# Moving the second layer's bias from TensorE products to adds on GpSimd (cross attention and a quantized feed-forward, 8 cores)

## The chip, the cores and the metric

One Trainium2 chip, one program on 8 of its cores, each with 1024 of the 8192 rows. The metric is the device time in microseconds of the slowest core; lower is better. Engines are named PE (TensorE), DVE (VectorE), ACT (ScalarE), POOL (GpSimd) and SP (SyncE, which here issues all transfers).

## The reference, cut to what matters

```python
x = x + xattn(layernorm(x), ctx, mask, Wq, bq, Wk, bk, Wv, bv, Wo, bo)   # B,S,E = 4,2048,512; 77 keys
x = x + ffn(layernorm(x), w_fc, b_fc, w_proj, b_proj)                    # hidden 2048
def lowprec_linear(x, w, b):      # x and w in blocks of 32: one exponent, 3 bits of mantissa
    return einsum('bsk,nk->bsn', block_quant(x), block_quant(w)) + b
def ffn(x): return lowprec_linear(gelu(lowprec_linear(x, w_fc, b_fc)), w_proj, b_proj)
```

The bias in question is `b_proj`, 512 numbers that are added to every row of the result.

## The kernel before, in words

A core holds its rows as 8 tiles of 128 rows by 512 columns (two groups of four; tile T is `x1[g][:, t, :]`). All engines run lists written out by hand, and semaphores tie them together.

**Quantizing.** DVE walks through `STREAM`: four jobs for `w_fc` ("wfc"), four for `w_proj` ("wp"), four pairs of normalized row tiles ("x"), eight tiles of the hidden layer ("hid"). Each job is a maximum over blocks of 32 (`block_max`, a reduction, L1228), an exponent step (`block_middle`, L1250, on DVE from the maximum), and a sum (`block_sum`, L1264, with two inputs in SBUF: the values and the broadcast exponents). For jobs that are turned by a transfer and aren't "hid", DVE also takes the rounding constant away again (`block_pairs` L1276, `block_less` L1290, a bf16 subtraction of two SBUF tensors). SP then transposes the bf16 result by transfers into `wpT`, `xqT` or `hqT` (`turn`: L330, L334, L343). A slot of the ring `q_mid`/`q_val` (3 deep) is written again only once the transposes of the job three places back have landed; DVE waits for that in `block_middle`.

**Attention and the second norm.** ACT seeds a PSUM bank with the input tile (`attn_seed` reads `xin`), PE adds the attention to it (`attend`), ACT writes the new residual to `x1` (`attn_out`). POOL computes the tiny per-row terms of the second norm: `minus_mean2` for tiles 0, 1 and 4 to 7, and `inverse_root2(n)` for a pair of tiles (L485 or L489, L494, L499, each on 128x2). ACT normalizes (`normalize`, L683) and signals `xn_done`.

**Feed-forward.** `fc(T, u)` on PE makes half of a tile's hidden values, ACT applies the gelu (L703), DVE quantizes, a transfer turns it, and `proj(T, u)` multiplies with `wpT` in four quarters. Before `proj(T, 0)` ACT puts the residual `x1`, divided by `UNSCALE`, into the PSUM bank (`proj_seed`, L671), and PE adds the bias by one product of constant rows (`unscale_rows`) with `bias_rows` (L1029). After the last quarter ACT reads the bank into `x1` (`projected`, L710) and SP stores the tile.

**The biases.** Both biases are split into three bf16 parts on POOL (`cut_bias`, L507 and L510), and `bias_to_rows` writes each part as one row of `bias_rows`: per part one transfer for `b_fc` and one for `b_proj` (L354). These six stand in SP's list ahead of `load_weights(6)` and `(7)` (1 MB each, for wp 2 and 3), the copy of `b_fc` to all rows (1 MB, L386), and the first transposes (wp 0). The copy to all rows serves the tiles in `SEEDED`, whose first-layer bias ACT puts into the bank (L690).

**POOL's list** from the second norm on: `minus_mean2(0)`, the three `cut_bias`, `minus_mean2(1)`, `inverse_root2(0)`, `mask_bias(1)` (L427), `scores_masked(1)` (L452), `inverse_root2(1)`, `alive(1)`, `minus_mean2(4)`, `(5)`, `inverse_root2(2)`, `minus_mean2(6)`, `(7)`, `inverse_root2(3)`, `sums_split(0)`, `sums_split(1)` (L459 and L461, 32x512, for column sums of `w_proj`; PE needs both in `proj(0, 3)`).

Of the kernel before, what the change touches and what calls it, by code (L numbers as in the profile page):

```python
# [6 lines left out]
ALU = mybir.AluOpType  # L7
# [7 lines left out]
P = 128  # L15
E = 512
# [34 lines left out]
BIAS_COLS = HC + KC  # L51
# [101 lines left out]
def xattn_ffn(nc, x, mask, ctxT, WkT, WqN, WvT, WoT, bq, bk, bv, bo, w_fc, b_fc, w_proj, b_proj, out):  # L153
    with ExitStack() as ctx:
        def sb(name, shape, dt):
            return ctx.enter_context(nc.sbuf_tensor(name, shape, dt))
# [4 lines left out]
        def sem(name):  # L161
            return ctx.enter_context(nc.semaphore(name))
# [10 lines left out]
        bias_rest = sb("bias_rest", [P, BIAS_COLS], F32)  # L173
        bias_part = sb("bias_part", [P, PARTS, BIAS_COLS], BF16)
        bias_rows = sb("bias_rows", [P, HID + E], BF16)
# [59 lines left out]
        bfc = w_in[:, 0, :]  # L235
        squared = ctx_in.rearrange("p c k -> p (c k)").bitcast(BF16)[:, 0:E]
# [16 lines left out]
        bk_in, bq_in, bv_in, bo_loaded, bias_in, bias_rep_in = (  # L253
            sem(n) for n in ("bk_in", "bq_in", "bv_in", "bo_loaded", "bias_in", "bias_rep_in"))
# [40 lines left out]
        def tile_of(T):  # L295
            return T // TILES, T % TILES
# [7 lines left out]
        def _(sp):  # L304
# [46 lines left out]
            def bias_to_rows(r):  # L351

                for first, n, left in ((0, HC, 0), (HC, KC, HID)):
                    sp.dma_start(bias_rows[r:r + 1, left:left + n * P].rearrange("o (p c) -> o p c", c=n),  # L354
                                 bias_part[:, r, first:first + n]).then_inc(bias_in, 16)
# [19 lines left out]
            sp.dma_start(bias_rest[:, 0:HC], b_fc.rearrange("(p c) -> p c", c=HC)).then_inc(rest_in, 16)  # L375
            sp.dma_start(bias_rest[:, HC:BIAS_COLS], b_proj.rearrange("(p c) -> p c", c=KC)).then_inc(rest_in, 16)
# [9 lines left out]
            sp.dma_start(bfc[:, :], b_fc.rearrange("(a n) -> a n", a=1).broadcast_to([P, HID])).then_inc(bias_rep_in, 16)  # L386
            turn(("wp", 0))
# [34 lines left out]
        def _(pool):  # L422
# [77 lines left out]

            def cut_bias(n):

                if n == 0:
                    pool.wait_ge(rest_in, 2 * 16)
                else:
                    pool.wait_ge(rest_less, n)
                nc.gpsimd.tensor_copy(bias_part[:, n, :], bias_rest[:, :]).then_inc(part_cut, 1)  # L507
                if n + 1 < PARTS:
                    pool.wait_ge(part_cut, n + 1)
                    nc.gpsimd.tensor_tensor(bias_rest[:, :], bias_rest[:, :], bias_part[:, n, :], ALU.subtract)\  # L510
                        .then_inc(rest_less, 1)
# [32 lines left out]
            alive(1)  # L544
            minus_mean2(4)
            minus_mean2(5)
            inverse_root2(2)
            minus_mean2(6)
            minus_mean2(7)
            inverse_root2(3)  # L550
            sums_split(0)
            sums_split(1)
        @block.scalar
        def _(act):
# [109 lines left out]
            def proj_seed(T):  # L664

                g, t = tile_of(T)
                if T < 2:
                    act.wait_ge(av_out, ALL_TILES)
                else:
                    act.wait_ge(proj_out, T - 1)  # L670
                nc.scalar.activation(proj_banks[T % 2][:, :], x1[g][:, t, :], ACT.Copy, scale=1.0 / UNSCALE)\  # L671
                    .then_inc(proj_seeded, 1)
# [178 lines left out]
        def _(pe):  # L851
# [148 lines left out]
            def fc(T, u):  # L1000
# [3 lines left out]
                if T == 0:  # L1004
                    pe.wait_ge(bias_in, 2 * PARTS * 16)
# [17 lines left out]
            def proj(T, u):  # L1023

                bank = proj_banks[T % 2]
                if u == 0:

                    pe.wait_ge(proj_seeded, T + 1)
                    nc.tensor.matmul(bank[:, :], unscale_rows[:, :], bias_rows[:, HID:HID + E], start=False,  # L1029
                                     stop=False, skip_group_check=True)  # L1030
# [495 lines left out]
```

## Time and profile before

| what | value |
|---|---|
| times of the kernel before | 149.3 and 151.86 us, median 150.58 us |
| the profiled execution | 148.06 us, its span on the slowest core 146.3 us |
| spans of the eight cores | 146.3, 145.2, 146.0, 144.4, 143.9, 144.5, 145.8, 144.2 us |
| mean granted clock of PE | 0.975 to 0.988 |
| busy on core 0 | PE 88%, PEld 50%, DVE 72%, ACT 57%, POOL 24% |
| chain that ended last | PE 28%, DVE 24%, issue 11%, DMA 11%, SPq 10%, ACT 9%, POOL 5% |

The span runs from the first to the last instruction; 1.76 us of the execution lie outside it. Times within the trace are microseconds from the start of the span. "DVE busy" is an average over the span: the first third of it waits for loads, the last tenth has no work for DVE. SPq is SP's queue of transfer issues. PEld is the loading of weights into PE, beside its products.

### The profile page before, as it was taken

The page shows a single profiled execution, that of the slowest core. Times are in us where ns is not written, and L with a number is a line of the kernel's source. Part 1 is how long each engine was busy: PE and PEld are TensorE (multiplying, and loading weights), DVE is VectorE, ACT ScalarE, POOL GpSimd, SP SyncE. Part 2 cuts the span into 40 slices and gives each one's busy share as a digit, 9 for nine tenths or more (in the row PEclk, how much of TensorE's full clock was granted, in tenths as well). Part 3 has the DMA queues.
Part 4 walks back from the last instruction along what each step waited for, and adds up shares of the span by engine and source line. Part 5 has one row for each costly group of instructions (what it writes and reads, how often), then busy time and mean ns, then how long its engine had stood idle before and what let it go on. Part 6 is the DMA issues. An engine that isn't in the chain of part 4 may idle for free.

```text
span 146.3 us, 2203 instructions; the slowest of 8 cores (143.9 to 146.3 us)
## 1 busy us (share of the span) xinstructions
PE 128.5 (88%) x756; PEld 73.2 (50%) x756; DVE 104.9 (72%) x136; ACT 83.3 (57%) x162; POOL 35.7 (24%) x66
## 2 busy tenths in 40 slices
PE   5999999699999954999997998997999998869690
PEld 1348898597466853755433433342444443333240
DVE  1490338529989996966999999999999997950000
ACT  7106326106579816897695999899149457223011
POOL 7400002904233693800027011371400000000000
PEclk9999999999999998799999999999999999999999
DMA  4999999999896129998062845357309359969712
GB/s 143 190 297 311 379 232 308 331 341 233 275 338 235 27 40 266 291 302 178 19 86 45 165 92 102 62 86 143 72 18 197 146 105 184 114 139 208 191 50 93
DMA packets 37508, 25.72 MB, mean 176 GB/s; under 512 B 30891, under 2 KB 31275, under 8 KB 36728
## 3 DMA queue, kind: packets, MB, share of 16 engines
q1 hardware_dynamic: 37496, 25.57, 71.2%
q8 instruction: 6, 0.10, 0.4%
q14 instruction: 6, 0.05, 0.2%
HBM read 16.38 MB, written 2.10 MB: 126 GB/s over the span
## 4 chain that ended last, share of the span: by engine, by line
PE 28%; DVE 24%; issue 11%; DMA 11%; SPq 10%; ACT 9%; POOL 5%; DVEq 1%; POOLq 0%; ACTq 0%
DVE q_val L1264 9%; DVE q_top L1228 9%; SPq L330 8%; PE fc_ps L987 7%; PE fc_ps L932 7%; DMA hqT<-q_val 6%; DMA wpT<-q_val 3%; PE attn_ps L951 3%; ACT hid L703 3%; PE attn_ps L1035 2%; PE fc_ps L919 2%; DMA xqT<-q_val 2%; POOL keysT L435 2%; DVE q_val L1290 2%; ACT fc_ps L690 1%
## 5 line engine op out<-in xcount | busy, mean ns | idle before, releaser
L1019 PE MATMUL fc_ps<-wfcT,xqT 128*128 128x512 bf16 x128 | 31.1, 379 | 0.9 <-ACT fc_ps L690 0.9
L1019 PEld LDWEIGHTS fc_ps<-wfcT,xqT 128*128 128x128 bf16 x128 | 12.3, 98 | 15.9 <-ACT fc_ps L690 1.9
L1264 DVE SCALAR_TENSOR_TENSOR q_val<-w_in,q_mid 128x1024 bf16<-128x1024 f32 (+1 forms) x14 | 19.0, 1373 | 0.1
L1264 DVE SCALAR_TENSOR_TENSOR q_val<-hid,q_mid 128x1024 bf16<-128x1024 f32 (+1 forms) x12 | 18.4, 1576 | 0.0
L1228 DVE TENSOR_REDUCE q_top<-hid 128x64 f32<-128x2048 f32 x8 | 18.1, 2279 | 0.1
L1035 PE MATMUL attn_ps<-wpT,hqT 128*128 128x512 bf16 x64 | 15.1, 379 | 3.4 <-DMA hqT<-q_val 3.4
L1228 DVE TENSOR_REDUCE q_top<-w_in 128x64 f32<-128x2048 f32 x7 | 16.0, 2280 | 2.7 <-DMA w_in<-in_w_fc 2.7
L703 ACT ACTIVATE hid<-fc_ps 128x1024 f32<-128x1024 f32 x16 | 15.9, 1012 | 2.6 <-DVE q_val L1264 2.6
L1035 PE MATMUL proj_ps<-wpT,hqT 128*128 128x512 bf16 x64 | 15.6, 379 | 0.8 <-DMA hqT<-q_val 0.8
L987 PE MATMUL fc_ps<-identb 128*128 128x512 bf16 x51 | 14.6, 428 | 1.8 <-DVE identb L1359 1.8
L1035 PEld LDWEIGHTS attn_ps<-wpT,hqT 128*128 128x128 bf16 x64 | 6.0, 98 | 11.6 <-DMA hqT<-q_val 3.0
L597 ACT ACTIVATE wfcT<-turn_ps 128x512 bf16<-128x512 f32 x16 | 9.0, 594 | 4.5 <-PE turn_ps L893 4.5
L1035 PEld LDWEIGHTS proj_ps<-wpT,hqT 128*128 128x128 bf16 x64 | 6.1, 98 | 8.2 <-issue 1.3
L1300 DVE BATCH_NORM_STATS2 bn<-xin 128x6 f32<-128x512 f32 x8 | 5.2, 682 | 6.0 <-DMA xin<-in_x 6.0
L683 ACT ACTIVATE xn<-x,shift,rstd 128x512 f32<-128x512 f32 x8 | 6.2, 804 | 5.7 <-POOL shift L499 5.7
L987 PEld LDWEIGHTS fc_ps<-identb 128*128 128x128 bf16 x51 | 5.2, 108 | 8.4 <-issue 3.4
L951 PE MATMUL attn_ps<-keysT,hid 128*128 128x77 f32 x64 | 7.6, 275 | 1.2 <-POOL keysT L435 1.2
L951 PEld LDWEIGHTS attn_ps<-keysT,hid 128*128 128x128 f32 x64 | 7.5, 192 | 2.0 <-issue 1.7
L690 ACT ACTIVATE fc_ps<-w_in 128x1024 f32<-128x1024 f32 x8 | 8.1, 1027 | 0.2
L889 PE MATMUL turn_ps<-identb,q_val 128*128 128x128 bf16 x72 | 7.9, 239 | 0.4 <-issue 0.3
L893 PE MATMUL turn_ps<-q_away,spans 128*128 128x128 bf16 x72 | 7.7, 235 | 0.0
L1290 DVE TENSOR_TENSOR q_val<-q_val,q_pair 128x1024 bf16<-128x1024 bf16 (+2 forms) x11 | 7.3, 688 | 0.3
(123 smaller groups left out, 204.6 us busy)
## 6 DMA issues: line engine op xcount, KB each, us to landing
w_in<-in_w_fc SPq DMA_DIRECT2D x16, 256.0 KB, 13.0
w_in<-in_w_proj SPq DMA_DIRECT2D x4, 1024.0 KB, 13.1
out<-x SPq DMA_DIRECT2D x8, 256.0 KB, 2.7
hid<-in_WkT SPq DMA_DIRECT2D x1, 1024.0 KB, 8.9
x<-in_WqN SPq DMA_DIRECT2D x1, 1024.0 KB, 11.6
xin<-in_x SPq DMA_DIRECT2D x2, 512.0 KB, 12.8
x<-in_WvT SPq DMA_DIRECT2D x1, 1024.0 KB, 16.0
hqT<-in_WoT SPq DMA_DIRECT2D x1, 1024.0 KB, 17.3
```

What stands on the lines that cost most here:

```text
L330: sp.dma_start_transpose(wpT[:, n * KC:(n + 1) * KC, r * P:(r + 1) * P], q_val[:, i % Q_RING, r * E:(r + 1) * E]).then_inc(done, 16)
L597: nc.scalar.activation(dst, src, ACT.Copy).then_inc(turned_out, 1)
L690: nc.scalar.activation(fc_ps[u][:, :], bfc[:, u * HALF:(u + 1) * HALF], ACT.Copy, scale=1.0 / UNSCALE)\
L703: nc.scalar.activation(hid[T % HID_RING][:, u * blocks:(u + 1) * blocks, :], fc_ps[u][:, :].rearrange("p (b j) -> p b j", j=BLK), ACT.Gelu ...
L932: mm = nc.tensor.matmul(bank[:, 0:S2], left, right, start=(c == 0), stop=(c == KC - 1))
L951: mm = nc.tensor.matmul(attn_ps[:, t * S2:(t + 1) * S2], xT[g][:, t, c, :], keysT[:, c, :], start=(c == 0), stop=(c == KC - 1))
L987: nc.tensor.matmul(warm_bank, identb[:, :], identb[:, :].rearrange("p (o n) -> p o n", o=1).broadcast_to([P, E // P, P]), start=True, stop ...
L1019: mm = nc.tensor.matmul(bank, xqT[:, T, c, :], wfcT[:, c, cols], start=False, stop=(c == KC - 1), skip_group_check=T in SEEDED)
L1035: mm = nc.tensor.matmul(bank[:, :], hqT[:, T % HQT_RING, c, :], wpT[:, c, :], start=False, stop=False, skip_group_check=True)
L1228: nc.vector.tensor_reduce(q_top[:, i % 2, 0:blocks_of(job)], src, AX.X, ALU.max, apply_absolute_value=True).then_inc(q_max, 1)
L1264: nc.vector.scalar_tensor_tensor(out=q_val[:, i % Q_RING, b.start * BLK:b.stop * BLK].rearrange("p (b j) -> p b j", j=BLK), in0=src, scala ...
L1290: nc.vector.tensor_tensor(values, values, pair, ALU.subtract).then_inc(q_less, 1)
```

## The change

`b_proj` no longer goes through the split, the rows and PE. A new transfer copies it to all 128 rows (`bproj_rep`, 128x512 f32, 256 KB, into the first tile of `xin[0]`, free once `attn_seed(0)` has read it), behind the copy of `b_fc` and ahead of the first transposes on SP. POOL adds it to each residual tile (`bias_to_residual(T)`), after the tile has been normalized, and `proj_seed(T)` on ACT waits for that add. The eight products L1029 are gone. The split and its tiles shrink to `b_fc` alone (16 instead of 20 columns, `bias_rows` 2048 instead of 2560 wide), with one load and three row transfers fewer. In POOL's list the adds of tiles 0 to 2 stand behind `alive(1)`, that of tile 3 behind `inverse_root2(2)`, of tiles 4 and 5 behind `sums_split(0)`, of tiles 6 and 7 at the end.

```diff
--- before.py
+++ after.py
@@ -48,7 +48,6 @@
 ATTN_SCALE = 1.0 / float(np.sqrt(np.float32(E)))
 
 PARTS = 3
-BIAS_COLS = HC + KC
 FIRST = WIDE // BLK - KC
 HALF_ROWS = WIDE // BLK
 
@@ -170,9 +169,9 @@
         minus_mean = sb("minus_mean", [P, 1], F32)
         wfcT = sb("wfcT", [P, KC, HID], BF16)
         wpT = sb("wpT", [P, HC, E], BF16)
-        bias_rest = sb("bias_rest", [P, BIAS_COLS], F32)
-        bias_part = sb("bias_part", [P, PARTS, BIAS_COLS], BF16)
-        bias_rows = sb("bias_rows", [P, HID + E], BF16)
+        bias_rest = sb("bias_rest", [P, HC], F32)
+        bias_part = sb("bias_part", [P, PARTS, HC], BF16)
+        bias_rows = sb("bias_rows", [P, HID], BF16)
         unscale_rows = sb("unscale_rows", [P, P], BF16)
         bo_rep = sb("bo_rep", [P, E], F32)
         bk_col = sb("bk_col", [P, KC], F32)
@@ -233,6 +232,7 @@
 
         sums_raw = bo_rep
         bfc = w_in[:, 0, :]
+        bproj_rep = xin[0][:, 0, :]
         squared = ctx_in.rearrange("p c k -> p (c k)").bitcast(BF16)[:, 0:E]
         wk = xT[1].rearrange("p t c r -> p (t c r)").rearrange("p (c f) -> p c f", c=KC)
         wq = x1[0].rearrange("p t e -> p (t e)").rearrange("p (c f) -> p c f", c=KC)
@@ -250,8 +250,8 @@
 
         ident_step, ident_ready, const_ready, mean_ready = (
             sem(n) for n in ("ident_step", "ident_ready", "const_ready", "mean_ready"))
-        bk_in, bq_in, bv_in, bo_loaded, bias_in, bias_rep_in = (
-            sem(n) for n in ("bk_in", "bq_in", "bv_in", "bo_loaded", "bias_in", "bias_rep_in"))
+        bk_in, bq_in, bv_in, bo_loaded, bias_in, bias_rep_in, bproj_in, bias_added = (
+            sem(n) for n in ("bk_in", "bq_in", "bv_in", "bo_loaded", "bias_in", "bias_rep_in", "bproj_in", "bias_added"))
         ctx_loaded, wk_loaded, wq_loaded, wv_loaded, wo_loaded = (
             sem(f"{n}_loaded") for n in ("ctx", "wk", "wq", "wv", "wo"))
         w_loaded = [sem(f"w_loaded{i}") for i in range(W_RING)]
@@ -350,9 +350,8 @@
 
             def bias_to_rows(r):
 
-                for first, n, left in ((0, HC, 0), (HC, KC, HID)):
-                    sp.dma_start(bias_rows[r:r + 1, left:left + n * P].rearrange("o (p c) -> o p c", c=n),
-                                 bias_part[:, r, first:first + n]).then_inc(bias_in, 16)
+                sp.dma_start(bias_rows[r:r + 1, :].rearrange("o (p c) -> o p c", c=HC), bias_part[:, r, :])\
+                    .then_inc(bias_in, 16)
 
             load_weights(0)
             sp.dma_start(ctx_in[:, :, :], ctxT).then_inc(ctx_loaded, 16)
@@ -372,8 +371,7 @@
             sp.dma_start(bo_rep[0:S2, :], bo.rearrange("(a n) -> a n", a=1).broadcast_to([S2, E])).then_inc(bo_loaded, 16)
             load_weights(3)
             load_weights(4)
-            sp.dma_start(bias_rest[:, 0:HC], b_fc.rearrange("(p c) -> p c", c=HC)).then_inc(rest_in, 16)
-            sp.dma_start(bias_rest[:, HC:BIAS_COLS], b_proj.rearrange("(p c) -> p c", c=KC)).then_inc(rest_in, 16)
+            sp.dma_start(bias_rest[:, :], b_fc.rearrange("(p c) -> p c", c=HC)).then_inc(rest_in, 16)
             load_weights(5)
             sp.dma_start(mask_in[1][:, :], mask_g[1]).then_inc(mask_loaded[1], 16)
             for r in range(PARTS):
@@ -384,6 +382,8 @@
             load_weights(7)
             sp.wait_ge(q_sum, sums_through(W_JOBS[W_RING]))
             sp.dma_start(bfc[:, :], b_fc.rearrange("(a n) -> a n", a=1).broadcast_to([P, HID])).then_inc(bias_rep_in, 16)
+            sp.wait_ge(av_seeded, 1)
+            sp.dma_start(bproj_rep[:, :], b_proj.rearrange("(a n) -> a n", a=1).broadcast_to([P, E])).then_inc(bproj_in, 16)
             turn(("wp", 0))
             turn(("wp", 1), 0)
             turn(("wp", 1), 1)
@@ -498,10 +498,19 @@
                     pool.wait_ge(nmean2_step, max(MEAN_ORDER.index(T) for T in (2 * n, 2 * n + 1)) + 1)
                 nc.gpsimd.tensor_tensor(shift2[:, r], nmean2[:, r], rstd2[:, r], ALU.mult).then_inc(ln2_ready, 1)
 
+            def bias_to_residual(T):
+
+                g, t = tile_of(T)
+                pool.wait_ge(xn_done, T + 1)
+                if T == 0:
+                    pool.wait_ge(bproj_in, 16)
+                nc.gpsimd.tensor_tensor(x1[g][:, t, :], x1[g][:, t, :], bproj_rep[:, :], ALU.add).then_inc(bias_added, 1)
+                pool.wait_ge(bias_added, T + 1)
+
             def cut_bias(n):
 
                 if n == 0:
-                    pool.wait_ge(rest_in, 2 * 16)
+                    pool.wait_ge(rest_in, 16)
                 else:
                     pool.wait_ge(rest_less, n)
                 nc.gpsimd.tensor_copy(bias_part[:, n, :], bias_rest[:, :]).then_inc(part_cut, 1)
@@ -542,14 +551,22 @@
             scores_masked(1)
             inverse_root2(1)
             alive(1)
+            bias_to_residual(0)
+            bias_to_residual(1)
+            bias_to_residual(2)
             minus_mean2(4)
             minus_mean2(5)
             inverse_root2(2)
+            bias_to_residual(3)
             minus_mean2(6)
             minus_mean2(7)
             inverse_root2(3)
             sums_split(0)
+            bias_to_residual(4)
+            bias_to_residual(5)
             sums_split(1)
+            bias_to_residual(6)
+            bias_to_residual(7)
         @block.scalar
         def _(act):
             def job_away(kind, n):
@@ -668,6 +685,7 @@
                     act.wait_ge(av_out, ALL_TILES)
                 else:
                     act.wait_ge(proj_out, T - 1)
+                act.wait_ge(bias_added, T + 1)
                 nc.scalar.activation(proj_banks[T % 2][:, :], x1[g][:, t, :], ACT.Copy, scale=1.0 / UNSCALE)\
                     .then_inc(proj_seeded, 1)
 
@@ -1002,7 +1020,7 @@
                 if u == 0:
                     wait_turned(("x", T // 2), T % 2)
                 if T == 0:
-                    pe.wait_ge(bias_in, 2 * PARTS * 16)
+                    pe.wait_ge(bias_in, PARTS * 16)
                     pe.wait_ge(unscale_ready, 1)
                     pe.wait_ge(job_out, len(JOBS))
                     pe.wait_ge(turned_out, unit_done(("wfc", 2 * u + 1), WIDE // E - 1))
@@ -1026,8 +1044,6 @@
                 if u == 0:
 
                     pe.wait_ge(proj_seeded, T + 1)
-                    nc.tensor.matmul(bank[:, :], unscale_rows[:, :], bias_rows[:, HID:HID + E], start=False,
-                                     stop=False, skip_group_check=True)
                 if T < 2:
                     wait_turned(("wp", u), WIDE // E - 1)
                 wait_turned(("hid", T), u)
```

## Rows read from the trace of the kernel before

**Rows 1.** Stretches, core 0: length, busy PE, PEld, DVE, ACT, POOL; clock, DMA.

```profile
72.50:84.00 11.50, 10.70 (x47) 4.61 (x45) 11.50 (x12) 9.66 (x19) 3.96 (x9) 1.00 0.58 98
...
105.00:124.00 19.00, 18.66 (x90) 8.38 (x88) 18.09 (x16) 11.19 (x18) 0.01 (x1) 1.00 0.59 123
```

**Rows 2.** Chain that ended last, core 0: start, duration, what.

```profile
126.74 3.35 DVE q_val L1264 x2
...
132.72 4.87 DMA hqT<-q_val
```

**Rows 3.** The bias products of the second layer, and the work behind the last.

```profile
L1029 PE MATMUL attn_ps<-bias_rows,unscale_rows x4: 379/379/379, 101.2 to 136.7; 128*128 128x512 bf16 x4
...
137.64 1.90 PE L1035 MATMUL attn_ps<-wpT,hqT 128*128 128x512 bf16 x8 [0.58 <-DMA hqT<-q_val]
```

**Rows 4.** SP's queue on core 0; last, the page's issue-to-landing of one copy.

```profile
46.72 4.65 SPq L354 DMA_DIRECT2D bias_rows<-bias_part  x6
51.41 1.14 SPq L317 DMA_DIRECT2D w_in<-in_w_proj  x2
52.71 0.39 SPq L386 DMA_DIRECT2D w_in<-in_b_fc  x1
54.40 20.60 SPq L330 DMA_TRANSPOSE wpT<-q_val  x8
...
w_in<-in_b_fc SPq DMA_DIRECT2D x1, 1024.0 KB, 13.7
```

**Rows 5.** A wait of DVE on core 0, from its timeline.

```profile
68.54 0.18 DVE L1250 TENSOR_SCALAR q_mid<-q_top 128x32 int32<-128x32 int32 x1 [1.31 <-DMA wpT<-q_val]
```

**Rows 6.** POOL on core 0, groups by shape: busy, mean ns, idle before.

```profile
L461 POOL TENSOR_TENSOR wp_sums<-bo_rep,wp_sums 32x512 bf16<-32x512 f32 x2 | 2.3, 1154 | 0.2
```

**Rows 7.** Core 1, timelines of POOL and DVE: POOL starts first.

```profile
25.99 0.79 POOL L427 TENSOR_TENSOR mask_in<-mask_in,key_bias 128x308 f32<-128x308 f32 x1
26.12 2.81 DVE L1264 SCALAR_TENSOR_TENSOR q_val<-w_in,q_mid 128x2048 bf16<-128x2048 f32 x1
```

**Rows 8.** Core 1: POOL starts while DVE runs two sums back to back.

```profile
75.48 2.28 DVE L1264 SCALAR_TENSOR_TENSOR q_val<-hid,q_mid 128x2048 bf16<-128x2048 f32 x1
75.94 1.87 POOL L485 TENSOR_TENSOR var<-sumsq,consts 128x2 f32<-128x2 f32 x1 [2.01 <-ACT ctx_in L661]
...
77.68 1.22 DVE L1264 SCALAR_TENSOR_TENSOR q_val<-w_in,q_mid 128x1024 bf16<-128x1024 f32 x1
```

**Rows 9.** Core 0: a reduction of DVE beside an add of POOL.

```profile
32.44 2.27 DVE L1228 TENSOR_REDUCE q_top<-w_in 128x64 f32<-128x2048 f32 x1
32.60 0.84 POOL L452 TENSOR_TENSOR sc<-sc,mask_in 128x308 f32<-128x308 f32 x1 [3.40 <-DVE sc L1311]
```

**Rows 10.** Core 0: what ends on POOL just ahead of the new adds.

```profile
77.37 2.16 POOL L499 TENSOR_TENSOR shift<-nmean,rstd 128x2 f32<-128x2 f32 x1
...
98.01 1.15 POOL L461 TENSOR_TENSOR wp_sums<-bo_rep,wp_sums 32x512 bf16<-32x512 f32 x1
...
103.85 1.16 POOL L461 TENSOR_TENSOR wp_sums<-bo_rep,wp_sums 32x512 bf16<-32x512 f32 x1
```

**Rows 11.** Core 0: DVE at those places.

```profile
80.66 1.22 DVE L1264 SCALAR_TENSOR_TENSOR q_val<-w_in,q_mid 128x1024 bf16<-128x1024 f32 x1
...
97.69 1.22 DVE L1228 TENSOR_REDUCE q_top<-xn 128x32 f32<-128x1024 f32 x1 [0.22 <-ACT xn L683]
...
99.35 1.22 DVE L1264 SCALAR_TENSOR_TENSOR q_val<-xn,q_mid 128x1024 bf16<-128x1024 f32 x1
...
105.60 0.35 DVE L1250 TENSOR_SCALAR q_mid<-q_top 128x128 int32<-128x128 int32 x2
```

**Rows 12.** POOL and ACT on core 0 at the first adds' end.

```profile
72.72 0.19 POOL L477 TENSOR_TENSOR centre<-sum,consts 128x1 f32<-128x1 f32 x1 [10.51 <-ACT x L651]
...
79.56 1.52 ACT L683 ACTIVATE xn<-x,shift,rstd 128x512 f32<-128x512 f32 x2 [1.59 <-POOL shift L499]
```

**Rows 13.** Core 1: the wait that is 0.22 us on core 0.

```profile
97.91 1.22 DVE L1228 TENSOR_REDUCE q_top<-xn 128x32 f32<-128x1024 f32 x1 [1.62 <-ACT xn L683]
```

## The prediction

> **What bounds the kernel now.** The page's averages (PE 88%, DVE 72%) mislead, so I read by stretch. From 72.5 to 84 us DVE is busy 11.50 of 11.50 us, from 105 to 124 it is busy 18.09 of 19.00 [rows 1]. PE looks as full there (18.66 of 19.00), but the chain that ended last says who leads: it runs through DVE's sums up to 130 us, then through the transpose of the hidden tile (4.87 us), and only then to PE [rows 2]. PE's last block of products had waited for that transpose [rows 3]. So from about 72 us to the end a microsecond taken from DVE is a microsecond of the kernel, and one of PE is worth little. Between 84 and 97 us ACT and PE are nearly level with DVE: at 97.69 DVE waits 0.22 us for ACT's normalized tile on core 0 [rows 11]. Delays of DVE before that point can be partly absorbed, later ones can't.
>
> **PE: eight products removed.** One takes at most 379 ns by its own row, and in a dense block eight products take 1.90 us, 0.24 us each [rows 3]. Eight are 1.9 us. The last stands ahead of a block that had waited 0.58 us for its transpose [rows 3], so it is worth nothing; the others lie in the stretches in which DVE leads. I take 0.2 us for all, with 0 and 1.9 as ends. If DVE's lead were gone, the 1.9 would count.
>
> **The small transfers.** Six row transfers hold SP for 4.65 us from 46.72; three would take about half, 2.3 us. The loads for wp 2 and 3 are issued at 51.41, then the copy of `b_fc` at 52.71, which waits for DVE's sum of wp 0 and so can't move; the first transposes are issued from 54.40 on [rows 4]. One load therefore enters the queue some 2.3 us sooner. The new copy is issued in the gap between 53.10 (52.71 + 0.39) and 54.40: its issue costs SP nothing, and its wait for `av_seeded` was met long before. Its bytes do cost: the 1 MB copy took 13.7 us to land behind two loads of 1 MB [rows 4], 4.6 us a MB at most, so 256 KB are up to 1.1 us ahead of the first transposes. The net is 1.2 us sooner (2.3 - 1.1), bounds 2.3 sooner and 1.1 later. DVE waits 1.31 us for those transposes at 68.54 on core 0 [rows 5], so up to 1.2 us of that wait goes. The smaller casts, the narrower memset and the shorter wait of `fc(0)` lie well ahead of their users: nothing.
>
> **When the adds can run.** With 13.7 us for the copy of `b_fc` from 52.71 and 1.1 more, the new copy lands at 67.5 at the latest, less the head start at 65. Three adds must then pass before `minus_mean2(4)`, which POOL starts at 72.72 after 10.51 us of idling [rows 12]. Three at about 1.25 us end near 69 to 71.5. That cover holds by 1.2 us at worst; if it fails, squares, normalization and everything behind on ACT slip by as much. `inverse_root2(2)`, `minus_mean2(6)` and `sums_split(1)` have other work or idle time ahead of them, and no `proj_seed` comes sooner than its add (tile 0's at 84). No wait on ACT bites.
>
> **What an add costs.** No row shows a 128x512 add. Near ones: 128x308 in 0.79 us [rows 7], 32x512 in 1154 ns [rows 6]. The second has the same row length, and by length alone the first gives 1.31 us; I take 1.2. This time is POOL's own and it has room. The price is what it does to DVE. When POOL starts first, a DVE sum with two SBUF inputs stands still: started at 26.12, 0.13 us behind an add of 0.79 us, the 2048-wide sum takes 2.81 us instead of 2.29 [rows 7], 0.52 us lost; cores 3 and 5 show the same pair. It is thus held until some 0.1 us before the add ends. When DVE is first, POOL waits: `var`, a 0.2 us piece, started at 75.94 in a sum and ended at 77.81, 0.05 us after the sum's end at 77.76, although the next sum had been issued back to back at 77.68 [rows 8]. So a waiting POOL instruction slips in at the handover. For two elements that costs DVE nothing; a 512-wide add that slips in should hold the next sum for 0.95 us. Beside a reduction neither suffers: 2.27 and 0.84 us, their usual lengths [rows 9]. So: 0 us for an add under a reduction, up to 0.95 us for any other. I take the upper end wherever the neighbour on DVE is a sum.
>
> What the row shows, both engines holding each other off in turn and not slowing each other, is also a rule of the Trainium skill (SBUF — State Buffer, Who interferes with whom): the pair of ports that the two engines share is one exclusive lock, held for a whole instruction, and issue order decides who waits. The trace agrees (2.81 against 2.29 us). Taken strictly it makes nearly every add outside a reduction cost its full length; that is the second rival's case.
>
> **The sum, by place.** *Adds 0 to 3.* DVE's list at 65 to 72 us is one short reduction among sums, and at 79.5, where POOL's `shift` ends (77.37 + 2.16) [rows 10], it has sums (80.66 and neighbours) [rows 11]. Three of the four are charged: 2.85 us. Against that stand 1.2 us of the transpose wait and 0.2 us of the wait at 97.69. Besides, `shift` took 2.16 us because a sum of DVE held it off, and ACT idled 1.59 us for it [rows 10, 12]; with DVE later those small pieces fall under its reductions and ACT may come sooner. I take 0.5 us for this, bounds 0 and 1.6. Net +0.95. *Adds 4 and 5.* They follow `sums_split(0)` at 99.16 (98.01 + 1.15) and meet the pair step and the sum at 99.35 and the subtraction behind [rows 10, 11]: 1.8 us. *Adds 6 and 7.* From 105.0 (103.85 + 1.16) on; the first meets `q_mid` at 105.60 (held until 106.2, 0.6 us), the second the sum behind it (0.95): 1.55 us. All three places together are 4.3 us, less 0.2 for PE: **+4.1 us**. On the profiled execution, 148.06, that is 152.2 us, 2.8% more. This execution lies below both timed runs; the median shown, 150.58, is the mean of two values 1.7% apart. I put the sum on 149.3, the middle of the three executions: 153.4 us.
>
> **The rivals.**
> *DVE isn't held (not slower).* The adds fall under reductions and waits, or DVE goes first at each handover. For it: reductions are a third of DVE's work, and the wait for ACT near 97 us, 0.22 on core 0 [rows 11], is 1.6 us on core 1 [rows 13] and longer than on core 0 on five more, so a delayed DVE has room there. Against it: the handover of rows 8. Decided by how many adds find a sum next: with two or fewer it is about +1.9 for them, less 1.2 for the transpose wait, 0.2 PE, 0.5 `shift`: 0, so 149.3 us.
> *Every add pays.* 8 times 0.95 = 7.6 us, nothing absorbed: 156.9 us. For it: POOL waits in front of each handover. Against: the waits named above.
> *PE bound after all.* If the removed products count in full (1.9) with the earlier transposes (1.2) and DVE is never held: 146.2 us. Against: rows 2 and 3.
> *The copy is late (slower by another way).* If SP's head start brings nothing, the first transposes come 1.1 us later instead of 1.2 sooner, 2.3 worse than in the sum: 155.7 us. For it: the queue is busy from 53 on, and the copy of `b_fc`, ahead of it, can't move. It decides from the point where the new copy lands past 68.9 us, since three adds then reach past 72.72. That the change doesn't remove what it says is excluded by the diff: L1029 is the only product that reads that row.
>
> **How the numbers follow.** Forecast case (+2.5 to +5.5 us): 0.50. Not held (-1 to +2.5): 0.25. Every add pays: 0.10. Late copy: 0.08. PE bound: 0.07. Two per cent, about what a measurement can tell from no change, is 3.0 us of 150.58. Slower by more: 0.41 of the forecast case, plus 0.10 and 0.08, is 0.59; within: the 0.09 of it below +3.0 and 0.25 are 0.34; faster by more: 0.07. The range leaves out most of the PE case and the top of the "every add" case: 149.3 + 0.4 = 149.7 below, 149.3 + 7.2 = 156.5 above. The likeliest case's own range is 151.8 to 154.8.
>
> **What would show it.** Right: sums, `q_mid` or subtractions of DVE stretched by up to 0.95 us beside POOL's new adds, 3.5 to 5 us in all from 65 us on; the adds 1.2 us or longer, the stretched ones after a DVE sum's end; the wait at 68.54 shorter; `minus_mean2(4)` at its old distance from `attn_out(5)`; the last product block still behind its transpose. Wrong: DVE's instructions at their old lengths beside the adds; adds mostly under L1228; ACT idle before L671; a gap on DVE that grows as much as the held sums cost, so that delays cancel.

## The result and the profile after

The changed kernel is slower: median 153.66 us of 11 runs (152.06 to 159.63), against 151.46 us for the kernel before on the same chip (10 runs, 148.59 to 153.71). The ratio is 1.0252, 95% interval 1.0168 to 1.0335, or 3.8 us of about 149 (2.5 to 5.0). The ratio leaves out the runs in which the chip clocked some cores down, the medians don't; the profiled execution (155.83 us) is one of those, and so the traces are compared on core 4, whose clock was undisturbed (0.989 after, 0.988 before): its span went from 143.9 to 148.6 us, +4.7.

First the new operation. The page, which is of core 0, has it in one group (operands, shapes, count, then busy and mean ns, then idle before):

```profile
L507 POOL TENSOR_TENSOR x<-x,xin 128x512 f32<-128x512 f32 x8 | 11.1, 1393 | 0.6 <-ACT xn L701 0.2
```

POOL's timeline on core 4 (start, duration) shows when the adds run and what stands around them:

```profile
63.10 5.09 POOL L507 TENSOR_TENSOR x<-x,xin 128x512 f32<-128x512 f32 x3 [1.39 <-DMA xin<-in_b_proj]
72.29 0.19 POOL L477 TENSOR_TENSOR centre<-sum,consts 128x1 f32<-128x1 f32 x1 [4.10 <-ACT x L668]
...
76.86 0.20 POOL L499 TENSOR_TENSOR shift<-nmean,rstd 128x2 f32<-128x2 f32 x1
77.01 1.27 POOL L507 TENSOR_TENSOR x<-x,xin 128x512 f32<-128x512 f32 x1
...
99.37 1.15 POOL L461 TENSOR_TENSOR wp_sums<-bo_rep,wp_sums 32x512 bf16<-32x512 f32 x1
100.60 3.52 POOL L507 TENSOR_TENSOR x<-x,xin 128x512 f32<-128x512 f32 x2
...
106.47 2.61 POOL L507 TENSOR_TENSOR x<-x,xin 128x512 f32<-128x512 f32 x2
```

An add takes 1.27 us alone; three take 5.09 and two take 3.52 where they had to wait for VectorE's instructions. DVE's timeline on the same core, over the same times:

```profile
63.17 1.54 DVE L1353 TENSOR_TENSOR sc<-sc,rsum 128x308 f32<-128x308 f32 x1
64.63 1.29 DVE L1292 TENSOR_SCALAR q_pair<-q_mid 128x128 int16<-128x128 int16 x1
...
67.09 1.65 DVE L1306 TENSOR_TENSOR q_val<-q_val,q_pair 128x1024 bf16<-128x1024 bf16 x1
...
76.10 2.28 DVE L1244 TENSOR_REDUCE q_top<-w_in 128x64 f32<-128x2048 f32 x1
...
98.87 1.22 DVE L1244 TENSOR_REDUCE q_top<-xn 128x32 f32<-128x1024 f32 x1
...
100.70 2.30 DVE L1280 SCALAR_TENSOR_TENSOR q_val<-xn,q_mid 128x1024 bf16<-128x1024 f32 x1
103.03 1.64 DVE L1306 TENSOR_TENSOR q_val<-q_val,q_pair 128x1024 bf16<-128x1024 bf16 x1
104.59 4.46 DVE L1244 TENSOR_REDUCE q_top<-hid 128x64 f32<-128x2048 f32 x2
```

And the same instructions before, core 4:

```profile
62.26 0.48 DVE L1337 TENSOR_TENSOR sc<-sc,rsum 128x308 f32<-128x308 f32 x1
62.66 0.22 DVE L1276 TENSOR_SCALAR q_pair<-q_mid 128x128 int16<-128x128 int16 x1
...
80.87 1.22 DVE L1228 TENSOR_REDUCE q_top<-xn 128x32 f32<-128x1024 f32 x1 [0.43 <-ACT xn L683]
...
96.97 1.22 DVE L1228 TENSOR_REDUCE q_top<-xn 128x32 f32<-128x1024 f32 x1 [1.61 <-ACT xn L683]
...
98.55 1.22 DVE L1264 SCALAR_TENSOR_TENSOR q_val<-xn,q_mid 128x1024 bf16<-128x1024 f32 x1
99.81 0.69 DVE L1290 TENSOR_TENSOR q_val<-q_val,q_pair 128x1024 bf16<-128x1024 bf16 x1
100.42 4.47 DVE L1228 TENSOR_REDUCE q_top<-hid 128x64 f32<-128x2048 f32 x2
```

Adds 0 to 2 stretch three instructions by 1.06, 1.07 and 0.96 us, 3.1 in all. Adds 4 and 5 stretch two by 1.08 and 0.95 (and `sums_split`'s own L461 one `q_mid` by 0.25), 2.3 in all. Add 3 lies under the reduction at 76.10, adds 6 and 7 under the two from 104.59 to 109.05, and nothing is stretched there. Five of eight are charged on this core.

On all eight cores adds 4 and 5 stretch the same two instructions and adds 6 and 7 none. Add 3 is free on cores 1 and 4 only: on the other six it is not over when its reduction ends, and one or both of the `q_mid` behind are stretched, by 0.25 to 1.05 us. On core 5 the two take 1.37 us, where they took 0.32 before:

```profile
78.03 1.37 DVE L1266 TENSOR_SCALAR q_mid<-q_top 128x128 int32<-128x128 int32 x2
```

Of this loss DVE gets back on core 4 what it used to wait for ACT: 1.61 us ahead of the reduction at 96.97 and 0.43 us at 80.87 are gone. From 96.97 to 98.87 the delay is 1.9 us, at the two reductions behind it 4.2 (100.42 to 104.59), at the end of the span 4.7.

SP's queue on core 4, for comparison with [rows 4], and below it the same two loads before:

```profile
46.19 1.84 SPq L353 DMA_DIRECT2D bias_rows<-bias_part  x3
48.09 2.31 SPq L317 DMA_DIRECT2D w_in<-in_w_proj  x2
52.22 0.34 SPq L384 DMA_DIRECT2D w_in<-in_b_fc  x1
52.60 0.53 SPq L386 DMA_DIRECT2D xin<-in_b_proj  x1
```

```profile
50.17 1.14 SPq L317 DMA_DIRECT2D w_in<-in_w_proj  x2
```

The two loads leave 2 us sooner (48.09 against 50.17), and the new copy lands at 63.0, where the first add starts (63.10).

Last, PE near the end, on core 1 before and after. These are the products of row tile 6's third quarter, then tile 7's first eight:

```profile
135.03 1.02 PE L1035 MATMUL proj_ps<-wpT,hqT 128*128 128x512 bf16 x4 [1.38 <-DMA hqT<-q_val]
135.89 0.38 PE L1029 MATMUL attn_ps<-bias_rows,unscale_rows 128*128 128x512 bf16 x1
136.65 1.90 PE L1035 MATMUL attn_ps<-wpT,hqT 128*128 128x512 bf16 x8 [0.38 <-DMA hqT<-q_val]
```

```profile
138.12 1.02 PE L1051 MATMUL proj_ps<-wpT,hqT 128*128 128x512 bf16 x4 [1.43 <-DMA hqT<-q_val]
139.79 3.27 PE L1051 MATMUL attn_ps<-wpT,hqT 128*128 128x512 bf16 x8 [0.64 <-DMA hqT<-q_val]
```

And one stretch of core 1 after (bounds, length, busy PE, PEld, DVE, ACT, POOL; granted clock, DMA share, GB/s):

```profile
140.00:144.00 4.00, 4.00 (x12) 1.51 (x11) 0.00 (x0) 0.00 (x0) 0.00 (x0) 0.57 0.01 4
```

The same eight products take 3.27 us and not 1.90. PE is busy 4.00 of 4.00 us in that stretch at a granted clock of 0.57, which is mostly the lower level, 1.2 GHz. Ahead of it PE had idled 1.43 and 0.64 us around four products; before, 1.38 and 0.38. Cores 1, 3 and 5 have such a block, no core of the kernel before has. The sum had no term for this.

### The profile page after: what moved, and what is told of

Read it like the earlier page. It is cut to its first block, busy times and chain, and to the rows that moved or that the text cites. A ratio compares the mean times of both kernels' runs of the same rounds, so it can differ in the third digit from the quotient of the medians.

```text
span 154.1 us, 2215 instructions; the slowest of 8 cores (148.6 to 154.1 us)
## 1 busy us (share of the span) xinstructions
PE 132.0 (86%) x748; PEld 76.6 (50%) x748; DVE 110.2 (72%) x136; ACT 83.3 (54%) x162; POOL 45.9 (30%) x74
## 4 chain that ended last, share of the span: by engine, by line
PE 21%; DVE 19%; DMA 18%; ACT 13%; issue 13%; SPq 8%; POOL 6%; DVEq 1%; POOLq 0%; ACTq 0%
DMA mask_in<-in_mask 10%; DVE q_val L1280 8%; DVE q_top L1244 6%; DMA hqT<-q_val 6%; PE fc_ps L950 4%; PE attn_ps L969 3%; ACT hid L721 3%; POOL rstd L494 3%; SPq L314 3%; PE proj_ps L958 3%; PE attn_ps L1051 2%; DVE q_mid L1266 2%; PE turn_ps L907 2%; DMA xqT<-q_val 2%; PE turn_ps L911 2%
## 5 line engine op out<-in xcount | busy, mean ns | idle before, releaser
L1005 PE MATMUL fc_ps<-identb 128*128 128x512 bf16 x51 | 13.9, 413 | 1.8 <-DVE identb L1375 1.8
L507 POOL TENSOR_TENSOR x<-x,xin 128x512 f32<-128x512 f32 x8 | 11.1, 1393 | 0.6 <-ACT xn L701 0.2
L969 PEld LDWEIGHTS attn_ps<-keysT,hid 128*128 128x128 f32 x64 | 8.8, 219 | 0.5 <-ACT x L670 0.2
L969 PE MATMUL attn_ps<-keysT,hid 128*128 128x77 f32 x64 | 8.9, 302 | 0.0
L1306 DVE TENSOR_TENSOR q_val<-q_val,q_pair 128x1024 bf16<-128x1024 bf16 (+2 forms) x11 | 8.3, 774 | 0.3
```

The costliest lines, as they stand in the source:

```text
L507: nc.gpsimd.tensor_tensor(x1[g][:, t, :], x1[g][:, t, :], bproj_rep[:, :], ALU.add).then_inc(bias_added, 1)
L969: mm = nc.tensor.matmul(attn_ps[:, t * S2:(t + 1) * S2], xT[g][:, t, c, :], keysT[:, c, :], start=(c == 0), stop=(c == KC - 1))
L1005: nc.tensor.matmul(warm_bank, identb[:, :], identb[:, :].rearrange("p (o n) -> p o n", o=1).broadcast_to([P, E // P, P]), start=True, stop ...
L1306: nc.vector.tensor_tensor(values, values, pair, ALU.subtract).then_inc(q_less, 1)
```

## The experiments

All ratios are against the kernel before on the same chip. "DVE busy" is the mean over the eight cores of the profiled execution. "Long block": cores on which row tile 7's first eight products take 2.4 us or more. "Wait": DVE's waits for transposes of `hqT` between 114 and 136 us, mean of eight cores. The ratio goes by the slowest core; "middle core" is the median span of the eight, in us above that of the kernel before on the same chip, mean over the runs that the ratio uses (for the changed kernel itself it is not on record; its middle core is at 149.5, those of the kernel before on the other chips at 144.8 to 145.8).

| kernel | ratio | 95% interval | middle core | DVE busy us | long block | wait us |
|---|---|---|---|---|---|---|
| before | 1 | | | 105.39 | 0 | 1.12 |
| after | 1.0252 | 1.0168 to 1.0335 | | 110.61 | 3 | 1.71 |
| e1_tiny | 1.0031 | 0.997 to 1.0093 | +0.6 | 105.40 | 2 | 1.48 |
| e2_first3 | 1.0264 | 1.0192 to 1.0337 | +1.7 | 107.74 | 2 | 1.88 |
| e3_mid2 | 1.0109 | 1.0015 to 1.0203 | +2.1 | 106.42 | 2 | 1.74 |
| e4_covered | 1.0064 | 0.9983 to 1.0146 | +0.2 | 105.05 | 5 | 1.63 |
| e5_noprod | 1.0108 | 1.006 to 1.0155 | +0.6 | 105.33 | 4 | 1.08 |
| e6_tiny_prod | 1.0031 | 0.9988 to 1.0075 | +0.6 | 105.53 | 0 | 2.11 |
| e7_covered_prod | 1.0101 | 1.0032 to 1.017 | +1.8 | 105.76 | 0 | 2.75 |
| e8_copy8 | 1.0101 | 1.0054 to 1.0147 | +2.1 | 107.16 | 4 | 1.89 |
| e9_only7 | 1.0238 | 1.0131 to 1.0345 | +1.8 | 105.28 | 4 | 1.14 |
| e10_no7 | 1.0033 | 0.9931 to 1.0134 | +0.4 | 105.37 | 2 | 1.09 |
| e11_covered7 | 1.0165 | 1.0033 to 1.0298 | +1.2 | 105.28 | 3 | 1.62 |
| e12_null | 0.9929 | 0.9849 to 1.0009 | −0.2 | 105.44 | 0 | 1.19 |

### Which adds cost: e1, e2, e3

The adds are cut to 2 of 512 columns, in all tiles (e1), in all but tiles 0 to 2 (e2), or in all but 4 and 5 (e3), so the second layer's bias is missing elsewhere. Transfers and waits stay as in the changed kernel.

```diff
-                nc.gpsimd.tensor_tensor(x1[g][:, t, :], x1[g][:, t, :], bproj_rep[:, :], ALU.add).then_inc(bias_added, 1)
+                n = E if T in () else 2        # e2: (0, 1, 2); e3: (4, 5)
+                nc.gpsimd.tensor_tensor(x1[g][:, t, 0:n], x1[g][:, t, 0:n], bproj_rep[:, 0:n], ALU.add)\
+                    .then_inc(bias_added, 1)
```

> The changed kernel with each of the eight adds cut to 2 of 512 columns (the bias is left out on the other 510); waits, transfers and PE as changed. The theory (adds hold DVE off by their length: five of eight did so in the changed kernel, 5.1 us, of which about 2 us were absorbed): the whole slowdown goes, ratio to the kernel before 0.985 to 1.00. The rival (the new copy ahead of the first transposes, or the waits on the adds, cost the time): still slower than before, ratio 1.015 or more.

> As the kernel with tiny adds, but tiles 0 to 2 get their full adds; the other five stay at 2 columns. In the changed kernel each of these three stretched one instruction of DVE by about 1 us, 3.1 us in all, but waits for ACT further on (0.4 and 1.6 us on most cores) could take up about 2. Theory: 1 to 1.5 us above the kernel with tiny adds. Rival (nothing is absorbed, DVE bounds from 62 us on): 3 us above.

> As the kernel with tiny adds, but tiles 4 and 5 get their full adds; the other six stay at 2 columns. They fall behind the last wait of DVE for ACT at about 97 us. Theory: both stretch a two-input instruction of DVE, about 2 us, and all of it reaches the end: 1.7 to 2.2 us above the kernel with tiny adds. Rival (room is left behind 97 us too, or PE bounds there): under 1 us above.

e1 takes DVE's busy time back to that of before (105.40 against 105.39) and the ratio from 1.025 to 1.003: the passes over the tiles are most of the slowdown. (The ratio forecast was 0.985 to 1.00; the interval, 0.997 to 1.009, reaches into it.) e2 adds 2.3 us of busy time to it, e3 1.0, and 2.3 and 1.0 are not yet the 5.2 of the changed kernel, because a stretch depends on what DVE does at that moment. DVE on core 4 in e2, and then in e3:

```profile
63.46 1.32 DVE L1294 TENSOR_SCALAR q_pair<-q_mid 128x128 int16<-128x128 int16 x1
...
65.95 1.65 DVE L1308 TENSOR_TENSOR q_val<-q_val,q_pair 128x1024 bf16<-128x1024 bf16 x1
...
97.92 1.22 DVE L1246 TENSOR_REDUCE q_top<-xn 128x32 f32<-128x1024 f32 x1 [0.22 <-ACT xn L703]
```

```profile
100.22 2.30 DVE L1282 SCALAR_TENSOR_TENSOR q_val<-xn,q_mid 128x1024 bf16<-128x1024 f32 x1
102.55 0.69 DVE L1308 TENSOR_TENSOR q_val<-q_val,q_pair 128x1024 bf16<-128x1024 bf16 x1
```

In e2 the wait for ACT shrank to 0.22 us, from 1.67 in e1: adds 0 to 2 are partly absorbed on this core, as the sum had it. Its ratio says otherwise. It stands 2.3 points, 3.5 us, above e1's, where 1 to 1.5 us were expected and 3 by the rival, and it is as high as that of the changed kernel with all eight adds. The middle core speaks for the sum: it is 1.1 us above e1's, as expected (145.9 to 147.2 us over the runs, against 144.9 to 146.2). The slowest core is on average 4.0 us above the middle one in e2 and 1.7 in e1. It is not always the same one, and in three of e2's five runs its granted clock was 0.943 to 0.953. In the profiled execution cores 3 and 7 reach `hid` 0 at 74.0 and 77.8 us (72.8 on core 4) and end last; core 7 had a granted clock of 0.77 between 20 and 40 us. So absorption is there on the middle core. Whether the adds or chance bring about the late cores, five runs don't decide; e9 further down has such cores without any adds.

In e3 one instruction is held on every core (+1.08), the subtraction behind it not, so 1.1 us and not the 2 us that were expected. The middle core rises by 1.5 us over e1's and the ratio by 0.8 points, 1.2 us. That fits a held instruction at that place reaching the end in full; the two intervals overlap, so the ratio alone does not show it.

### Adds under reductions: e4

All eight adds in full, the result complete, each started by a wait on DVE's own counters so that it runs under a long reduction.

```diff
+            pool.wait_ge(q_less, less_through(("x", 1)))
             bias_to_residual(0)
 ...
+            pool.wait_ge(q_sum, sums_through(("hid", 3), 0))
             bias_to_residual(4)
             bias_to_residual(5)
+            bias_to_residual(6)
+            pool.wait_ge(q_middle, STEP["hid", 4] + 1)
+            bias_to_residual(7)
```

> All eight full adds, result complete, but POOL starts each where DVE begins a reduction over 1024 or 2048 columns: tile 0 under the maximum of hid 0, 1 under that of wp 2, 2 under wp 3, 3 under hid 2 and 3, 4 to 6 under hid 4 and 5, 7 under hid 6. Theory: no two-input instruction of DVE is stretched by an add, the time is that of the kernel with tiny adds, ratio to the kernel before 0.985 to 1.005, and below the changed kernel by 3 to 4 us. Rival (the adds cost by the memory traffic or by POOL's list, wherever they stand): as slow as the changed kernel, ratio 1.02 or more.

POOL on core 4, and DVE under it:

```profile
101.24 1.27 POOL L507 TENSOR_TENSOR x<-x,xin 128x512 f32<-128x512 f32 x1 [3.54 <-issue]
...
109.23 3.97 POOL L507 TENSOR_TENSOR x<-x,xin 128x512 f32<-128x512 f32 x3 [4.35 <-issue]
```

```profile
101.03 4.47 DVE L1249 TENSOR_REDUCE q_top<-hid 128x64 f32<-128x2048 f32 x2
...
109.02 4.47 DVE L1249 TENSOR_REDUCE q_top<-hid 128x64 f32<-128x2048 f32 x2
```

Both engines run at their own lengths, and so on all eight cores: the 64 adds take 1.26 to 1.28 us each, no instruction of DVE is stretched beside one, and the ratio falls by 1.9 points (3 to 4 us below the changed kernel were expected, it is 2.8). POOL does the same eight adds: what they cost depends on where they stand. The ratio is not settled to the point, though: the two kernels further down that cover their adds in the same way have 1.010 (e7) and 1.017 (e11).

### One input or two: e8

The adds become in-place copies of the tile (the bias is left out).

```diff
-                nc.gpsimd.tensor_tensor(x1[g][:, t, :], x1[g][:, t, :], bproj_rep[:, :], ALU.add).then_inc(bias_added, 1)
+                nc.gpsimd.tensor_copy(x1[g][:, t, :], x1[g][:, t, :]).then_inc(bias_added, 1)
```

> As after, but the eight GpSimd adds become in-place copies of the same 128x512 tile, one input in place of two (the second layer's bias is left out of the output). If what holds VectorE is GpSimd's second input (two reads at once): no stretched VectorE instruction beside the copies and a ratio like e1_tiny's 1.003. If any GpSimd pass over the tile holds VectorE: the same places as in after are stretched by the copy's own length (0.5 to 1.2 us each), and the ratio is 1.01 to 1.025.

A copy takes about 0.61 us (shortest 602 ns, median 614 over all cores). It still holds DVE, for less: on core 4, where the sum of 1.22 us delays the first copy, the subtraction takes 0.98 us, not 0.69.

```profile
64.57 3.07 POOL L507 COPY x<-x 128x512 f32<-128x512 f32 x3 [1.97 <-DMA xin<-in_b_proj]
```

```profile
65.51 0.98 DVE L1306 TENSOR_TENSOR q_val<-q_val,q_pair 128x1024 bf16<-128x1024 bf16 x1
```

Over all cores a held instruction gains 0.2 to 0.5 us (0.5 to 1.2 were expected). DVE's busy time is 1.8 us above before, with the adds it was 5.2. So a second input on POOL isn't the condition; the shorter pass holds DVE for less.

### The eight products: e5, e6, e7

e5 is the kernel before without the eight products (bias left out). e6 is e1 and e7 is e4 with the products kept at their places, over rows of zeros.

```diff
@@ e5, from before
-                    nc.tensor.matmul(bank[:, :], unscale_rows[:, :], bias_rows[:, HID:HID + E], start=False,
-                                     stop=False, skip_group_check=True)
@@ e6, from e1; e7, from e4
+                    nc.tensor.matmul(bank[:, :], unscale_rows[:, :], bias_rows[:, HID:HID + E], start=False,
+                                     stop=False, skip_group_check=True)
```

> The kernel before without its eight bias products of 512 columns in the second layer (the output lacks that bias; transfers, GpSimd and VectorE as before). The prediction's step: 0.2 us sooner, ratio about 0.998, because the products stand in PE's waits. The rival that the first four runs and the trace of after suggest: the product filled a gap in PE's work near the end; without it the granted clock falls to its lower level there on some cores, and one block of eight products at 135 to 140 us takes 3.0 to 3.6 us in place of 1.89; where that block is on the slowest core it costs 1.1 to 1.7 us, so a ratio of 1.00 to 1.01 and at least two of eight cores with such a block. No such block on any core would refute the rival.

> As e1_tiny (adds of 2 columns, the changed transfers), but with the eight products put back at their places, over rows of zeros (the second layer's bias is left out of the output in all but 2 columns). If the products kept the clock up: no block of eight over 2.2 us between 134 and 142 us on an undisturbed core, and a ratio 0.005 to 0.01 below that of e1_tiny (1.003), so 0.993 to 1.0. If e1_tiny stood at 1.003 for another reason (transfers, waits on the adds): the ratio stays at 1.003 or rises by the products' own 0.2 us.

> As e4_covered (all eight adds in full, each under a long reduction of VectorE), with the eight products kept, over rows of zeros: the output is complete. If the clock near the end is what e4_covered lost: 0.995 to 1.002, below its 1.006. If not, 1.006 to 1.008. Neither theory gives a version more than 1 per cent faster than before, since the adds then only take the place of what the products did.

Taking 1.9 us of work from PE gained nothing: by the slowest core the kernel is 1.1% slower (1.6 us, interval 0.9 to 2.3), by the middle core 0.6 us. The same kernel measured against itself strays by 0.7% (e12 below), so that there is no gain holds, and the size of the loss is open. Core 0 of e5:

```profile
137.13 3.35 PE L1033 MATMUL attn_ps<-wpT,hqT 128*128 128x512 bf16 x8 [0.69 <-DMA hqT<-q_val]
```

Four of its cores have the long block. From the two reductions of `hid` 2 and 3 to the end these four take 45.2 to 45.4 us, the other four 43.3 to 43.9; in the kernel before it is 43.0 to 43.9 on seven cores and 45.0 on core 0, which has no such block. With the products kept (e6, e7) no core has it. But neither gained by that: e6 stands where e1 did (0.993 to 1.0 was expected if the clock was what e1 lost), and e7 is at 1.010, not below e4 and above both its forecasts. The trace of e7 shows where that went, core 1:

```profile
124.97 0.23 PE L886 MATMUL turn_ps<-identb,q_mid 128*128 128x128 bf16 x1 [3.63 <-DVE q_mid L1273]
125.04 4.44 PE L1058 MATMUL proj_ps<-wpT,hqT 128*128 128x512 bf16 x12
```

PE had idled 3.63 us, and the next twelve products took 4.44 us in place of 2.75 (four cores of e7, one of e6, one of after; none of before). The idle came from DVE, which waited for a transpose. The same wait on core 4 of before, of e6 and of after:

```profile
123.48 0.23 DVE L1250 TENSOR_SCALAR q_mid<-q_top 128x128 int32<-128x128 int32 x1 [1.08 <-DMA hqT<-q_val]
```

```profile
126.89 0.23 DVE L1270 TENSOR_SCALAR q_mid<-q_top 128x128 int32<-128x128 int32 x1 [2.39 <-DMA hqT<-q_val]
```

```profile
128.22 0.23 DVE L1266 TENSOR_SCALAR q_mid<-q_top 128x128 int32<-128x128 int32 x1 [1.65 <-DMA hqT<-q_val]
```

The last column of the table sorts the kernels in two: 1.08 to 1.19 us with the transfers of before (mean of 40 cores 1.12), 1.48 to 2.75 with those of the change (72 cores, 1.87). That is 0.7 us more of waiting, 70 us after the changed transfers have run. SP's queue shows where 0.4 of it arises. These are its three transposes at that point (`hid` 3's second half and `hid` 4), on core 4 of before and of e6:

```profile
116.70 3.98 SPq L343 DMA_TRANSPOSE hqT<-q_val  x3
```

```profile
118.79 4.36 SPq L343 DMA_TRANSPOSE hqT<-q_val  x3
```

The third one is the one that DVE waits for. Between the end of the second's issue and the start of the third's SP leaves 0.10 us on all 40 cores and 0.51 to 0.53 us on all 72, though DVE's sum is done before the second's issue ends. The rest is landing: 4.0 us from its issue on the 40 cores, 4.3 on the 72. Why SP stands there, no run here shows. Its list is three issues shorter in those nine kernels, and all nine also share POOL's eight instructions and ACT's waits for them; the runs don't take these apart.

### Which of the products: e9, e10, e11, and before against itself, e12

```diff
@@ e9 and e10, from before, where the product stood without a condition; e11 is e7 with the same condition
+                    if T == 7:                 # e9 and e11; e10: if T != 7
+                        nc.tensor.matmul(bank[:, :], unscale_rows[:, :], bias_rows[:, HID:HID + E], start=False,
+                                         stop=False, skip_group_check=True)
```

In e9 the bias is missing in tiles 0 to 6, in e10 in tile 7; e11 is complete.

> The kernel before with the bias products of row tiles 0 to 6 left out and only that of row tile 7 kept (the output lacks the second layer's bias in the first seven row tiles). If what the products do for the clock is done by the one that stands in PE's gap ahead of row tile 7: a ratio of 0.995 to 1.003, and no block of eight products over 2.2 us between 134 and 142 us on any core not late before. If it is the sum of all eight: about 1.01, as e5_noprod, with such blocks on two to four cores.

> The mirror image: the kernel before without the bias product of row tile 7 alone (the output lacks the bias in the last row tile). One product of 0.38 us less. If that one carries the effect: 1.005 to 1.012 and the long block (3.0 to 3.6 us in place of 1.89) on two to five of eight cores. If it is the sum of all eight, or chance: 1.000, no long block.

> As e4_covered (all adds in full under long reductions), with one product over rows of zeros kept, that of row tile 7; the output is complete. If that product removes e4_covered's long blocks and nothing else matters: 0.997 to 1.003, below e4_covered's 1.006. If e7_covered_prod's 1.010 holds whatever is done at row tile 7, the covered adds cost by themselves (waits on GpSimd, a lower clock elsewhere): 1.005 to 1.01.

> The kernel before, unchanged, as a measurement of its own against itself. It says how far a ratio strays by chance and gives a second profile of eight cores. If the eight products together keep the clock at its higher level before row tile 7's products: no core with a block of eight at 3.0 to 3.6 us after 134 us (it would be 0 of 32 cores with all eight products, against 30 of 80 without some or all). If the first profile of before was luck: two to four cores with such a block. Ratio 1.000 within 0.005.

The idea that the one product ahead of tile 7 keeps the clock up fell: with it alone (e9, e11) four and three cores still have the long block, and without it alone (e10) two do. Core 2 of e10:

```profile
134.12 1.02 PE L1036 MATMUL proj_ps<-wpT,hqT 128*128 128x512 bf16 x4 [1.36 <-DMA hqT<-q_val]
135.84 3.50 PE L1036 MATMUL attn_ps<-wpT,hqT 128*128 128x512 bf16 x8 [0.70 <-DMA hqT<-q_val]
```

What holds over all profiles: with all eight products (before twice, e6, e7) 0 of 32 cores have the block, with some or none of them 31 of 80. Cores of one execution aren't independent, but there are four executions on one side and ten on the other, each of these ten with two to five such cores. In the profiled execution e9's time isn't due to products: three of its cores reach `hid` 0 at 76.2 to 76.9 us, with a granted clock of 0.83 between 20 and 60 us, long before any of them; those three end last, at 149.8 to 150.6. e11's 1.017 is above both its forecasts, and no run says why. e12 says how to read the rest: the same kernel against itself came out at 0.993, beyond the 0.005 that was allowed, so ratios within 0.7% of 1 (e1, e4, e6, e10) are no difference, and those at 1.010 to 1.011 (e3, e5, e7, e8) are little more than that. None of the versions beats the kernel before.

## Why the prediction was right, and which of its steps were not

*DVE bounds, and an add costs where DVE can't share with it.* Right and shown: e1 and e4 each take the stretches and most of the slowdown away, one by removing the passes, the other by moving them. The price was 0.95 us, it measured 0.95 to 1.08; the add was taken at 1.2 us and is 1.27. The rule of the Trainium skill (SBUF — State Buffer, Who interferes with whom), one lock for a whole instruction with issue order deciding, fits: the held instruction is longer by about the add less 0.2 to 0.3 us. The same section says that `tensor_scalar` can enter a mode in which it uses both port pairs and then contends too; the trace agrees as far as that `q_pair`, a `tensor_scalar` with one SBUF input, went from 0.22 to 1.29 us. In which mode it ran, the trace does not tell.

*Adds 0 to 3: three of four charged, 2.85 us, 1.9 absorbed.* On core 4: three of four, 3.1 us, 2.0 absorbed (1.61 and 0.43), all of it in waits for ACT's normalized tile, for which the prediction had 0.2 us. The 1.2 us of waiting for the transposes of `wpT` did not exist on that core; on cores 0, 1, 5 and 6 of before DVE waited 0.3 to 2.6 us for them, and on no core of the changed kernel. The small pieces of `shift` did fall under reductions: `var`, `rstd` and `shift` took 2.00, 1.56 and 0.69 us on core 4 before and 0.20, 0.71 and 0.20 after. ACT's wait for `shift`, 1.6 to 2.8 us on seven cores before, is gone on all eight. The prediction had put 0.5 us on this.

*Adds 4 and 5: 1.8.* 2.0 from the adds and 0.25 from L461.

*Adds 6 and 7: 1.55.* Failed: 0. The prediction set them against DVE at its old time, [rows 11]; with DVE 4 us later they start at 106.47, under two reductions that run to 109.05. Its own earlier terms had moved the target.

*PE's products: −0.2, ends 0 and 1.9.* Failed: e5 measures +1.6 us (0.9 to 2.3), and +0.6 by the middle core. The prediction put no cost on taking them out. With some or all of them gone the granted clock is lower during row tile 7's first products on some cores, and never was with all eight in place.

*Small transfers: 1.2 us sooner.* The loads left 2 us sooner and the copy landed at 62.2 to 64.0 us on six cores and at 67.3 and 67.5 on two (65 to 67.5 forecast), but the kernel's time shows no gain: e6, which changes the transfers and little else, is at 1.003 (0.999 to 1.0075), and its waits for `hqT` are 1 us longer than before's.

*The sum.* Predicted +4.1, measured +3.8 (2.5 to 5.0). On core 4 up to the reductions of `hid` 2 and 3: 0.9 of delay that was there before the first add (a term that the sum did not have; the cores of before differ by more among themselves, `hid` 0 starts at 69.9 to 73.2 us), 3.1 − 2.0, and 2.3, which makes 4.3 of the 4.2 seen, and 0.5 behind them, of which the longer `hqT` wait is all. On the cores with the long block some 1.4 us more come at the end. So 1.55 us too much for adds 6 and 7 stood against too little for PE and the transposes; part of the hit is luck. Of the rivals, "every add pays" failed at adds 6 and 7, on two cores at add 3, and in the waits that absorbed 2 us, "DVE isn't held" at five stretched instructions, the late copy and PE as the bound at the rows above. That 153.4 us lies so near the median of 153.66 also rests on its base of 149.3 us, while the kernel before had a median of 151.46 here.

*Open:* why one execution's clock falls on some cores and not on others; why SP issues one transpose 0.4 us later in the changed kernels; why e7 and e11 are no better than e4; and why e2's slowest core stands so far above its middle one.

## What to carry to other kernels

Before work is moved to GpSimd beside a busy VectorE, list for each new instruction which VectorE instruction it will start against, at the times that hold after the change; an add of 128x512 was free under a reduction and cost about 1 us beside a sum, a subtraction or a small one-input instruction. Where it must run, tie it to the start of a long reduction. And products that stand in idle time of TensorE are not a gain when they go, and may cost: take them out alone and look at the next block's length and granted clock before counting a gain.

## What the runs showed of the hardware that was not expected

- TensorE's clock near the end: blocks of eight products of 1.89 us took 2.5 to 3.6 us on 31 of 80 cores where bias products were missing, at a granted clock of 0.57 in the stretch on core 1 of after. On that core PE had idled 1.4 and 0.6 us around four products ahead of them. After a gap of 3.63 us (e7) twelve products took 4.44 us in place of 2.75. The Trainium skill (TensorE: Matmul & The Clock Gate, Part 1) ties the granted pulses to how busy PE has been of late; that fits, but which gap is long enough no run here separates.
- One-input VectorE instructions were held as long as two-input ones: `q_pair` (int16) took 1.29 us and not 0.22, `q_mid` (int32) gained up to 1.06.
- SyncE left 0.10 us between two issues of transposes on 40 of 40 cores, and 0.51 to 0.53 us at the same place on 72 of 72 in the nine kernels whose list is three issues shorter some 70 us earlier.
- GpSimd's in-place copy of 128x512 takes 0.61 us, half of its add, and holds VectorE for 0.2 to 0.5 us.
